# Fused weight products placed inside the last attention turn, and second-layer expert tiles in tile order

**Profiler page.** How to read it: one execution, slowest core, us unless ns; L and a number is a source line. 1 busy time by engine, 2 the same in 40 slices (tenths; PEclk the granted TensorE clock), 3 DMA queues, 4 the chain that set the end, 5 groups by cost and what they waited for, 6 DMA issues and landing times. The chain is left out here.

```text
span 1928.7 us, 41802 instructions
## 1 busy us (share of the span) xinstructions
PE 1789.2 (93%) x11920; PEld 1328.8 (69%) x11920; DVE 1367.3 (71%) x3354; ACT 989.7 (51%) x1887; POOL 653.2 (34%) x825
## 2 busy tenths in 40 slices
PE   3999999999999999977999959999999999999997
PEld 2566665655665655546899947777777777777775
DVE  6888888888888888747734436666666666666665
ACT  1555555555555555535534425555555555555552
POOL 2222222222222222215766623333333333333311
PEclk9999999999999999979999979999999999999998
DMA  2561222122222122204623210000000000000000
GB/s 88 147 199 55 65 65 65 60 63 65 65 65 64 60 63 66 100 1 143 207 83 92 82 57 6 12 11 11 11 11 11 11 11 11 11 11 11 11 6 11
DMA packets 106335, 105.52 MB, mean 55 GB/s; under 512 B 13576, under 2 KB 76424, under 8 KB 106024
## 3 DMA queue, kind: packets, MB, share of 16 engines
q1 hardware_dynamic: 102184, 96.44, 16.7%
q0 software_dynamic: 4096, 8.40, 1.3%
HBM read 58.58 MB, written 46.14 MB: 54 GB/s over the span
## 5 line engine op out<-in xcount | busy, mean ns | idle before, releaser
L523 ACT ACTIVATE probs<-ps_b 128x512 f32<-128x512 f32 (+1 forms) x704 | 364.1, 561 | 347.0 <-PE ps_b L336 339.0
L639 DVE TENSOR_REDUCE neg_part<-ps_a 128x4 f32<-128x512 f32 x640 | 407.6, 684 | 29.4 <-PE ps_a L315 27.7
L778 POOL TENSOR_SCALAR_AFFINE_SELECT probs<-probs 128x512 f32<-128x512 f32 x256 | 163.8, 640 | 564.0 <-ACT probs L523 564.0
L315 PE MATMUL ps_a<-k_z,q_pk 128*128 128x512 f32 x640 | 314.1, 493 | 10.4 <-DVE neg_part L639 10.4
L336 PE MATMUL ps_b<-q_max,k_z 128*128 128x512 f32 (+3 forms) x1024 | 287.3, 336 | 6.4 <-ACT probs L523 5.8
L336 PEld LDWEIGHTS ps_b<-q_max,k_z 128*128 128x128 f32 x1024 | 182.7, 189 | 72.3 <-ACT probs L523 51.3
L352 PE MATMUL ps_o<-probs,v_pk 128*32 128x512 f32 (+3 forms) x2048 | 191.8, 447 | 0.0
L315 PEld LDWEIGHTS ps_a<-k_z,q_pk 128*128 128x128 f32 x640 | 123.0, 192 | 52.1 <-DVE neg_part L639 33.9
L1541 PE MATMUL ps<-xn,phi_k 128*128 128x130 f32 x1024 | 118.5, 276 | 0.0
L1541 PEld LDWEIGHTS ps<-xn,phi_k 128*128 128x128 f32 x1024 | 116.0, 191 | 0.1
L1398 POOL TENSOR_TENSOR qn_lo<-phi_q,qn_hi 128x512 fp32r<-128x512 f32 x64 | 93.8, 1476 | 61.6 <-ACT qn_hi L1641 60.4
(11 more groups left out here) (290 smaller groups left out, 3964.4 us busy)
## 6 DMA issues: line engine op xcount, KB each, us to landing
k_z<-k_scratch SPq DMA_DIRECT2D x256, 48.0 KB
q_pk<-q_scratch SPq DMA_DIRECT2D x256, 48.0 KB
k_scratch<-kq_hi SPq DMA_DIRECT2D x32, 256.0 KB, 2.9
q_scratch<-kq_hi SPq DMA_DIRECT2D x32, 256.0 KB, 3.1
x_sorted<-zeros SPq DMA_DIRECT2D x12, 512.0 KB, 4.7
x_in<-x_sorted SPq DMA_DIRECT2D x24, 256.0 KB, 2.8
y_sorted<-y_go SPq DMA_DIRECT2D x24, 256.0 KB, 2.4
k_scratch<-kq_lo SPq DMA_DIRECT2D x16, 256.0 KB, 2.9
```

The source lines that it names most:

```text
L315: pe.matmul(bank, q_pk[:, ga, s * P:(s + 1) * P], k_z[:, ga, :, kb * P:(kb + 1) * P], start=kb > s, stop=True, skip_group_check=True).then ...
L523: act.activation(probs[:, s % 2, h0:h0 + heads, 0:n], ps_b[score_bank(B_BANKS, UNITS, g, u)][:, 0:heads * n].rearrange("p (h c) -> p h c", ...
L639: dve.tensor_reduce(neg_part[:, ga % 2, s, :, kb], ps_a[score_bank(A_BANKS, BLOCKS, ga, k)][:].rearrange("p (h c) -> p h c", h=GH), AX.X, ...
L778: pool.affine_select(out=diag, in_=diag, compare_op=ALU.is_ge, fill=0.0, base=0, pattern=[[0, GH], [-1, P]], channel_multiplier=1).then_in ...
```

**Starting point.**

- time, median of 3 runs: 1930.32 us (1928.18 to 1931.31)
- profiled execution: time, span: 1930.41 us, 1928.7 us
- PE (TensorE matmuls) busy: 1789.2 us (93%)
- DVE (VectorE) busy: 1367.3 us (71%)
- ACT (ScalarE) busy: 989.7 us (51%)
- POOL (GpSimd) busy: 653.2 us (34%)
- granted TensorE clock, mean: 0.979 of full

**Computes.**

```python
x = x + _L0_attn_ref(_layernorm(x), ...)      # 16 heads of 8, softmax
x = x + _L0_ffn_ref(_layernorm(x), ...)       # shared expert + one of 32 experts
x = x + _L1_attn_ref(_layernorm(x), ...)
x = x + _L1_ffn_ref(_layernorm(x), ...)

# in _L1_attn_ref, 16 heads of 64
q, k, v = split(x @ W_qkv)
phi_q, phi_k = relu(q @ RF), relu(k @ RF)     # per head
kv = einsum('bhnr,bhnd->bhrd', phi_k, v)
out = einsum('bhnr,bhrd->bhnd', phi_q, kv) / (phi_q . sum_n phi_k + 1e-6)
out = out @ W_out + b_out

# in _L1_ffn_ref
comb = top-2 softmax weights per token and expert
h = silu(x @ wg) * (x @ wu) * comb            # comb only on the 16 routed experts
out = h @ wd                                  # 2 shared experts of 64, 16 routed of 32
```

**Patch.** The 48 matmuls of the combined weights leave the routing stage. They run in eight groups at set places of turn b = 16 of the first attention, into the attention's own PSUM banks; ScalarE's copies and VectorE's low halves go with them. In the routing stage `starts` becomes BF16, and the factor of 128 is applied after the sum instead of before. In the first expert stage, ScalarE instead of VectorE takes the high half of the shared weights, and VectorE prepares the first batch before it takes the low half. In the second layer, TensorE does gate, comb and up of one expert tile before the next tile's gate, and the first half of the transposes of g_sb moves ahead of the normalizer's matmuls. In the last turn, the gate of tile 2 is no longer done ahead.

```diff
+FUSED = ((2, 0), (2, 1), (0, 0), (0, 1), (1, 0), (2, 2), (1, 1), (2, 3))
+FUSED_AT = {(0, 2): (0,), (0, 3): (1,), (1, 3): (2, 3, 4), (2, 0): (5,), (2, 3): (6,), (3, 3): (7,)}
+BANK_READ = {1: 1, 5: 2, 7: 6}
+LOW_AT = {(2, 0): (2,), (2, 2): (3, 4), (3, 1): (6,)}
...
+        fused_banks = (ps_b[1], ps_b[1], ps_a[0], ps_a[1], ps_a[2], ps_b[1], ps_b[0], ps_b[1])
+        PRELOADED = 16 * (SLOTS // ZERO_TILES + len(mem["preload"]))
...
+            def fused(n):
+
+                kind, part = FUSED[n]
+                if n == 0:
+                    pe.wait_ge(s_next, PRELOADED)
+                    pe.wait_ge(s_exp, UNITS * STEPS)
+                if n == 2:
+                    pe.wait_ge(s_max, BLOCKS * STEPS)
+                if n in BANK_READ:
+                    pe.wait_ge(s_fhigh, BANK_READ[n])
+                for c in range(4 if kind < 2 else 2):
+                    if kind < 2:
+                        pair = 4 * part + c
+                        last = pe.matmul(fused_banks[n][:, P * c:P * (c + 1)], w_t[:, 8 * kind + pair, :],
+                                         rf[:, pair, :], start=True, stop=True)
+                    else:
+                        pair = 2 * part + c
+                        last = pe.matmul(fused_banks[n][:, 2 * P * c:2 * P * (c + 1)], w_t[:, 16 + pair, :],
+                                         w_out1[:, pair, :], start=True, stop=True)
+                last.then_inc(s_fused, 1)
...
                         side_jobs(b, g, s)
+                        if isinstance(b, int) and b == NB:
+                            for n in FUSED_AT.get((g, s), ()):
+                                fused(n)
...
+                        if isinstance(b, int) and b == NB:
+                            for n in FUSED_AT.get((g, s), ()):
+                                kind, part = FUSED[n]
+                                act.wait_ge(s_fused, n + 1)
...
+                                act.copy(dst, fused_banks[n][:]).then_inc(s_fhigh, 1)
...
+                        if isinstance(b, int) and b == NB:
+                            for n in LOW_AT.get((g, s), ()):
+                                kind, part = FUSED[n]
+                                dst = (w_qf, w_kf)[kind][:, :, part * 512:part * 512 + 512]
+                                dve.wait_ge(s_fhigh, n + 1)
+                                dve.tensor_tensor(dst[:, 1], fused_banks[n][:], dst[:, 0].bitcast(F32),
+                                                  ALU.subtract).then_inc(s_flow, 1)
...
-        starts = sb("starts", [P, TILES, E0])
+        starts = sb("starts", [P, TILES, E0], BF16)
+        base_b = sb("base_b", [P, E0], BF16)
...
-        @block.tensor
-        def _(pe):
-
-            for bank in range(8):
...
-            for bank in range(8):
-                act.wait_ge(s_f, bank + 1)
...
-                act.copy(dst, ps[:, bank, :]).then_inc(s_fa, 1)
...
-            then(dve.tensor_scalar(base[:], base[:], float(P), None, ALU.mult))
-            then(dve.tensor_tensor(starts[:], chosen[:], base[:].unsqueeze(1).broadcast_to(tile_e), ALU.mult))
+            assert SLOTS <= 256
+            then(dve.tensor_copy(base_b[:], base[:]))
+            then(dve.tensor_tensor(starts[:], chosen[:], base_b[:].unsqueeze(1).broadcast_to(tile_e), ALU.mult))
             then(dve.tensor_reduce(pos_f[:], starts[:], AX.X, ALU.add))
-            then(dve.tensor_tensor(pos_f[:], pos_f[:], rel[:], ALU.add))
+            then(dve.scalar_tensor_tensor(pos_f[:], pos_f[:], float(P), rel[:], ALU.mult, ALU.add))
             then(dve.tensor_copy(pos[:], pos_f[:]))
-            for bank in range(4):
-                dst = (w_qf, w_kf)[bank // 2][:, :, (bank % 2) * 512:(bank % 2) * 512 + 512]
-                dve.wait_ge(s_fa, bank + 1)
-                dve.tensor_tensor(dst[:, 1], ps[:, bank, :], dst[:, 0].bitcast(F32), ALU.subtract).then_inc(s_fd, 1)
...
+            act.copy(w_sh[:, 0, :], stage[:]).then_inc(s_split, 1)
             act.activation(sg[:, 0, 0:1], stage[:, 0:1], ACT.Silu).then_inc(s_tab, 1)
...
-            dve.tensor_copy(w_sh[:, 0, :], stage[:]).then_inc(s_split, 1)
+            prepare(0, 0)
             dve.wait_ge(s_split, 1)
             dve.tensor_tensor(w_sh[:, 1, :], stage[:], w_sh[:, 0, :].bitcast(F32), ALU.subtract).then_inc(s_split, 1)
-            prepare(0, 0)
...
-        + [("gate", 1), ("gate", 2), ("comb", 1), ("up", 1), ("comb", 2), ("up", 2)]
+        + [(kind, i) for i in (1, 2) for kind in ("gate", "comb", "up")]
         + [("kvw", n) for n in range(2)]
-        + [("gate", 3), ("gate", 4), ("comb", 3), ("up", 3), ("comb", 4), ("up", 4)]
+        + [(kind, i) for i in (3, 4) for kind in ("gate", "comb", "up")]
...
                 gate_or_up(b, "gate", 1)
-                gate_or_up(b, "gate", 2)
...
                 for i in tiles:
-                    if not (last_turn(b) and i < 3):
+                    if not (last_turn(b) and i == 1):
                         gate_or_up(b, "gate", i)
-                for i in tiles:
                     if i:
...
+            def transposed_g(b, i):
+                if exists(b):
+                    wait(pe, s_gsb, b, G_BANKS, 2 + i, G_BANKS * NB)
+                    for j in range(4):
+                        last = pe.transpose(ps[:, OUT + i, tile(j)], g_sb[:, 4 * i + j, 0:D], ident[:])
+                    last.then_inc(s_gt, 1)
...
                     last.then_inc(s_cps, 1)
+                transposed_g(b, 0)
                 if exists(b):
...
                 expert_tiles(b, (0,))
-                if exists(b):
-                    wait(pe, s_gsb, b, G_BANKS, G_BANKS, G_BANKS * NB)
-                    for i in range(2):
-                        for j in range(4):
-                            last = pe.transpose(ps[:, OUT + i, tile(j)], g_sb[:, 4 * i + j, 0:D], ident[:])
-                        last.then_inc(s_gt, 1)
+                transposed_g(b, 1)
                 expert_tiles(b, (1, 2))
```

More of the change, by code:

```diff
@@ L119, in layer0_attention @@
     top, chosen, rel, run = mem["top"], mem["chosen"], mem["rel"], mem["run"]
+    w_qf, w_kf, w_vo = mem["w_qf"], mem["w_kf"], mem["w_vo"]
+    w_t, rf, w_out1 = mem["w_t"], mem["rf"], mem["w_out1"]
     with ExitStack() as ctx:
@@ L211, in layer0_attention @@
         s_rank, s_run = sem("s_rank"), sem("s_run")
+        s_fused, s_fhigh, s_flow = sem("s_fused"), sem("s_fhigh"), sem("s_flow")
         STEP4 = GROUPS
@@ L302, in _ @@
             body(NB - 1)
-            sp.wait_ge(s_next, 16 * (SLOTS // ZERO_TILES + len(mem["preload"])))
+            sp.wait_ge(s_next, PRELOADED)
         @block.tensor
@@ L544, in body @@
                             act.copy(xt_hi[:], ps_m[1][:]).then_inc(s_xh, 1)
+                        if isinstance(b, int) and b == NB:
+                            for n in FUSED_AT.get((g, s), ()):
+                                kind, part = FUSED[n]
+                                act.wait_ge(s_fused, n + 1)
+                                if kind < 2:
+                                    dst = (w_qf, w_kf)[kind][:, 0, part * 512:part * 512 + 512]
+                                else:
+                                    dst = w_vo[:, 4 * part:4 * (part + 1), :].rearrange("p h d -> p (h d)")
+                                act.copy(dst, fused_banks[n][:]).then_inc(s_fhigh, 1)
             act.wait_ge(s_split, 11)
@@ L831, in sem @@
             return ctx.enter_context(nc.semaphore(name))
-        w_t, rf, w_out1 = mem["w_t"], mem["rf"], mem["w_out1"]
-        starts = sb("starts", [P, TILES, E0])
+        starts = sb("starts", [P, TILES, E0], BF16)
+        base_b = sb("base_b", [P, E0], BF16)
         slots_f = sb("slots_f", [P, E0])
@@ L840, in routing @@
         pos_f = sb("pos_f", [P, TILES])
-        ps = ctx.enter_context(nc.psum_tensor("ps_r", [P, 8, 512], F32))
         s_d = sem("s_d")
-        s_f = sem("s_f")
-        s_fa, s_fd = sem("s_fa"), sem("s_fd")
         s_score = mem["own_act"]
         block = ctx.enter_context(nc.Block())
-        @block.tensor
-        def _(pe):
-            for bank in range(8):
[L853 to L862, removed]
         @block.scalar
```

**Outcome.** Change in run time: -0.28%.

The changed kernel takes 1922.76 us (median of 14 runs, 1918.94 to 1926.09), the kernel before 1929.14 us (median of 14 runs, 1924.63 to 1932.65). The ratio is 0.9972 with a 95% interval of 0.9962 to 0.9982, so it is faster by 0.28%, or 5.4 us of 1929.14 (the two medians themselves lie 6.4 us apart).

What follows compares the result with a forecast made beforehand. Engines waiting in a chain bound the switch to the first experts; a VectorE and ScalarE chain bounds second-layer tiles. Terms 5.4 - 1.0 + 2.0 - 0.5 = 5.9 us gave 1924.4 us, between 1917.5 and 1929.

Steps and rivals of the forecast that it cites:

- The first experts' start: At the switch from routing to first experts: the tokens' places end the stage, so the first normalization starts 5.4 us earlier.
- The products in the last attention turn: First attention's last turn: the moved products should fit into TensorE's waits, at a price of 0.5 us.
- A longer stretch at the low clock: After a longer pause of TensorE at the switch: a longer stretch at the low clock, costing another 0.5 us.
- The second layer: Second layer's turns: transposes fill the ksum wait, 0.5 us a turn, but only 0.15 us is won, 2 us in 15 turns.
- The last turn: Second layer's last turn: loses about 0.5 us, since the gate of tile 2 no longer fills a wait.
- The rival: Second layer: TensorE waits for VectorE's product in each tile, 0.7 us more a turn, ending near 1935 us; chance of slower 0.08.

**Why the prediction was right, and where its terms were not.**

The main cause of the 5.4 us is that the combined weight products no longer stand in the routing stage but in the pauses of the last attention turn. The first normalization of the first experts then comes 5.3 us sooner after the routing's start, and the turn that takes the products in gets 1.8 us or more shorter; 3 us of this are given back in the first experts. With the products put back into the routing and everything else of the change kept, the kernel was as slow as before (ratio 1.0006, 0.9992 to 1.0019). With the second layer's order put back instead, the gain stayed (0.9976, 0.9962 to 0.999).

Where the time went, by stretches of the profiles (two of the kernel before, one after):

| stretch | before | after | change |
|---|---|---|---|
| last attention turn, from the last score product | 21.3, 22.0 | 19.6 | -1.8 to -2.4 |
| routing to first normalization | 11.5, 11.7 | 6.3 | -5.3 to -5.5 |
| first to last normalization, first experts | 81.6, 81.7 | 84.7 | +2.9 to +3.0 |
| second layer's turn b = 1, outside the loop | 48.2, 48.1 | 47.3 | -0.9 |
| one turn in the loop | 48.25, 48.23 | 48.25 | 0 |
| turn 15, outside the loop too, from ScalarE's copy of the combination weights (comb_t) to the next | 44.1, 44.1 | 43.3 | -0.8 |
| last turn, from that copy to the end | 15.6, 15.8 | 16.9 | +1.0 to +1.3 |

The sum is -4.5 to -5.7 us, and the timed difference 5.4 us (3.5 to 7.3). Two stretches without a change in them are left out, since they differ from profile to profile by as much as the effect: up to the last score product (834 to 840 us in changed kernels, 839 and 842 before), and from the first experts' last normalization to turn b = 1 (231.8 us after, 230.6 to 234.7 in other changed kernels, 232.1 and 231.0 before). Whether chance alone moves the first of them isn't shown; if not, it comes on top of the sum.

- **The first experts' start was forecast 5.4 us earlier, since the tokens' places would end the routing, and 5.3 us were measured.** The reading behind it was right: the places were known 3.4 us before the last copy of w_vo ended, and the first normalization stood behind that copy and the split of the shared weights. Now it starts 0.7 us after the places' last instruction starts, instead of 5.0. The BF16 multiply was taken at half of 2.29 us and took 1.23. The Trainium skill, in "VectorE: DVE Perf Modes", section "The perf-mode tier table", lists a tensor_tensor of 2048 elements at 1224 ns in bf16 and 2293 ns in fp32, and tensor_reduce without a faster mode. The trace agrees in all three: 1.23 us, 2.29 us, and 2.29 us for the reduction, whose input became BF16 as well.
- **The products in the last attention turn were priced at 0.5 us, and the turn got 1.8 us or more shorter.** The price itself was near: the products with w_o start 0.35 us later, behind a group of the moved ones. What the step left out is the clock. By filling the pauses the products keep TensorE's granted clock at the higher of its levels (2.4 GHz, where half is 1.2): 0.96 of it on average over the stretch, against 0.63 and 0.58 before. The eight products with w_o took 1.05 us instead of 2.05, the transposes ahead of the router 0.63 instead of 1.09, the router's products 1.05 instead of 1.89. Without any of the moved products, the turn took 21.56 us at 0.64, 2.0 us more than with them.
- **A longer stretch at the low clock behind the longer pause of TensorE was priced at 0.5 us.** It came: the clock stayed at half for 9.4 us from the first normalization on, where it had been 6.9, and the step from the second to the third normalization took 7.19 us instead of 6.35, which is 0.8 us. But the first experts' stretch gives back 3.0 us in all, and the sum had nothing for the rest. About 0.6 us is the new split (TensorE's first transposes wait for the low half; with the old split the stretch took 84.0 us instead of 84.7), and 1.5 us lies in the fifth batch, where the granted clock falls to half once more (6.59 us instead of 5.05). With the products put back into the routing the stretch took 83.9 us, so only 0.8 of the 3.0 us goes with their place. What was missing at the two places, 2.3 us of gain or more and 2.5 of loss, nearly cancels, and that is luck.
- **The second layer was forecast at 0.15 us in each of 15 turns, 2 us in all; it gives nothing in the loop, and 0.9 and 0.8 us in the two turns outside it.** That these come near the 2 us is luck as well. The argument was that VectorE's chain from the normalizer to the last tile sets the turn, and so the filled wait for ksum isn't won as such. That it isn't won is right, but the step left out ScalarE's link of that chain, and it took all turns for alike. In the loop, ScalarE's table load of 1.28 us stands behind the wait for the first gate and so in the chain ahead of the first SiLU. In the turns outside the loop it stands ahead of that wait, and there the new order gives its 0.9 and 0.8 us. With the table loads taken out, the new order took 47.24 us a turn and the old one 48.04; with the load only moved ahead of the wait by a SiLU of one column, the new order took 47.35. So the order is worth 0.8 us a turn, some 10 us in 13 turns, and the load's place hides it.
- **The last turn was forecast to lose 0.5 us, since the gate of tile 2 no longer fills a wait, and lost 1.0 to 1.3** (16.9 us from the copy of comb_t to the end, against 15.6 and 15.8). With the old order put back into the changed kernel it took 14.2 us, at a granted clock of 1.00 instead of 0.85, so the clock moves it by as much as the term.
- **The rival, that in the new order TensorE waits for VectorE's product in each tile, 0.7 us more a turn**, fell: a turn in the loop took 48.25 us in both. The waits of that kind on the matmuls are 0.2 us each (2.7 us in 12 waits), and they were 0.3 before (4.1 us in 14). Weight loads wait so twice a turn instead of once (10.6 us in 26 waits, 7.5 in 14 before), which the turn's length doesn't show.

The Trainium skill, in "ScalarE: Activation LUTs", section "What ACT_TABLE_LOAD costs", gives about 1283 ns for the load and some 1380 ns for a drain. The trace agrees on the first with 1283 ns. It shows no second part here: the load that was moved ahead starts 0.03 us after the end of the copy ahead of it, and the next activation starts 0.01 us after the load's end.

**What to carry to other kernels.**

Work of TensorE taken out of a serial stage and put into a stretch where TensorE mostly waits can pay twice: the stage ends earlier, and the stretch keeps its granted clock. A reorder that fills a wait gives only what the next link of the chain lets through; look at that link on every engine, and look at a turn in the loop and at one outside of it, since the same lines can be placed differently. Where ScalarE changes tables in a loop, see whether the load stands before or behind the wait, and move it ahead with an activation of one column.

**What the runs showed of the hardware.**

- More work on TensorE made a latency-bound stretch shorter. With 48 matmuls more in its pauses it took 19.6 us, without them 21.3 to 22.0, with the granted clock at 0.96 to 0.98 of full with them and at 0.57 to 0.64 without.
- In the first experts the clock falls a second time, to half for a few us in the fifth batch, in every changed kernel and in neither profile of the kernel before. It costs 1.4 to 1.6 us each time. Its cause is open; TensorE waits 2.4 us shortly before it, but just as long where the clock doesn't fall.
- A table load of 1.28 us on an engine that is busy half of the time cost 0.9 us in each turn of the new order, because of where it stood; in the old order the loads cost 0.2 us a turn.
